# Second attention's keys and values projected during the first expert layer, a third bank for transposed exponentials, a shorter routing, and softmax denominators from a column of ones

**Trace summary.** How to read it: one execution, slowest core, us unless ns; L and a number is a source line. 1 busy time by engine, 2 the same in 40 slices (tenths; PEclk the granted TensorE clock), 3 DMA queues, 4 the chain that set the end, 5 groups by cost and what they waited for, 6 DMA issues and landing times. The chain is left out here.

```text
span 1090.7 us, 21291 instructions
## 1 busy us (share of the span) xinstructions
PE 791.0 (73%) x6374; PEld 503.6 (46%) x6375; DVE 758.1 (70%) x2468; ACT 568.5 (52%) x1479; POOL 466.0 (43%) x575
## 2 busy tenths in 40 slices
PE   2698888888883598750578888756349999999950
PEld 1233333333352243320245454435238999999940
DVE  7988878888158422257756777636977788788768
ACT  2046665667622444544468888842226556556522
POOL 5634443341021557743213232312245666667634
PEclk9769999999875769985779999978559999999985
DMA  7857765662015223342000000004912222222339
GB/s 248 178 113 160 138 118 117 130 133 45 3 59 193 64 79 94 99 146 87 8 15 23 16 23 9 1 1 173 417 60 70 90 91 89 89 87 93 89 123 306
DMA packets 106265, 111.18 MB, mean 102 GB/s; under 512 B 10448, under 2 KB 97376, under 8 KB 105440
## 3 DMA queue, kind: packets, MB, share of 16 engines
q1 hardware_dynamic: 91056, 76.46, 26.2%
q0 software_dynamic: 11520, 31.47, 9.3%
q10 hardware_dynamic: 3616, 2.36, 0.9%
HBM read 75.07 MB, written 35.19 MB: 101 GB/s over the span
## 5 line engine op out<-in xcount | busy, mean ns | idle before, releaser
L495 ACT ACTIVATE a_E<-a_psB 128x512 f32<-128x512 f32 x256 | 145.6, 597 | 94.5 <-PE a_psB L685 78.7
L550 DVE TENSOR_REDUCE a_nm<-a_psA 128x2 f32<-128x512 f32 x256 | 165.6, 686 | 34.4 <-PE a_psA L655 33.7
L1918 PE MATMUL L_t_psG<-L_t_xT,L_t_wtile 128*128 128x128 f32 x1280 | 159.5, 278 | 1.7 <-ACT L_t_xT L1682 1.7
L1918 PEld LDWEIGHTS L_t_psG<-L_t_xT,L_t_wtile 128*128 128x128 f32 x1280 | 153.9, 193 | 12.6 <-issue 10.5
L1652 POOL DMA_INDIRECT L_results<-L_t_y,L_target x120 | 119.2, 993 | 73.2 <-DVE L_t_y L1835 51.5
L1646 POOL DMA_INDIRECT L_t_x<-L_normed,L_source x120 | 116.6, 972 | 66.1 <-PE L_t_psX L1904 41.9
L685 PE MATMUL a_psB<-a_qstk,a_kstk 60*128 60x256 bf16 x512 | 96.2, 287 | 21.7 <-ACT a_E L495 20.0
L655 PE MATMUL a_psA<-a_kstk,a_qstk 60*128 60x256 bf16 x512 | 100.8, 297 | 3.4 <-DMA a_kstk<-a_stack 2.7
L961 ACT ACTIVATE a_E<-a_S,a_nmax 128x128 f32<-128x128 f32 x256 | 98.7, 392 | 0.0
L1709 ACT ACTIVATE L_t_wtile<-L_wup 128x1024 f32 x80 | 83.5, 1045 | 21.8 <-issue 12.6
L701 PE MATMUL a_psND<-a_E,a_vpad 128*32 128x256 f32 x1024 | 87.1, 415 | 9.8 <-issue 9.2
(11 more groups left out here) (253 smaller groups left out, 1792.3 us busy)
## 6 DMA issues: line engine op xcount, KB each, us to landing
L_t_rows<-L_results SPq DMA_DIRECT2D x24, 512.0 KB, 4.6
a_stack<-a_hi SPq DMA_DIRECT2D x32, 192.0 KB, 2.6
a_qstk<-a_stack SPq DMA_DIRECT2D x32, 192.0 KB
a_kstk<-a_stack SPq DMA_DIRECT2D x32, 192.0 KB
a_stack<-a_mid SPq DMA_DIRECT2D x32, 128.0 KB, 2.4
L_normed<-L_r_xn SPq DMA_DIRECT2D x2, 2048.0 KB, 8.3
L_wdown<-in_L_down SPq DMA_DIRECT2D x1, 4096.0 KB, 35.0
L_wup<-in_L_up SPq DMA_DIRECT2D x1, 3072.0 KB, 17.1
```

What stands on the lines that cost most here:

```text
L495: nc.scalar.activation(E[:, c % 8], psB[c % 2][:], ACT.Exp, scale=SCALE0).then_inc(b_exp, 1)
L550: nc.vector.tensor_reduce(nm[:, v, tt, 4 * k + e:4 * k + e + 3:2], score_bank(b, c)[:], AX.X, ALU.max, negate=True).then_inc(a_max, 1)
L1918: last = nc.tensor.matmul(psG[b.u][:, f * P:f * P + P], wtile[:, b.u % 2, k, f * P:f * P + P], xT[:, b.u % 2, k, :], start=(k == 0), stop= ...
```

**Old kernel.**

| what | before |
|---|---|
| time, median of 3 | 1091.83 us |
| profiled execution, its own time | 1092.65 us |
| its span in the trace | 1090.7 us |
| mean granted TensorE clock | 0.858 |
| busy: PE, DVE, ACT, POOL | 791.0, 758.1, 568.5, 466.0 us |
| second attention, 640 to 680 us: PE, DVE, ACT busy of 40 us; clock | 32.0, 28.3, 34.1; 1.0 |
| first routing, 340 to 380 us: clock | 0.64 |
| second routing, 751 to 760 and 772.7 to 802 us: clock | 1.0, 0.50 |
| DMA share, 16 to 24 us and 32 to 40 us | 1.05, 0.96 |
| POOL's multiply in the second routing, 128x320 | 0.72 us in most of its 16 |

**Computes.**

```python
# second cross attention (L1_xattn): 16 heads of 16, cond is the context (128 rows a batch)
q = _w8a8_linear(x, wq, bq)               # activations and weights rounded to 8 bits, per row
k = cond @ wk.T + bk
v = cond @ wv.T + bv
attn = softmax(q k^T / sqrt(16) + mask)   # mask per query and key
o = attn @ v
return _w8a8_linear(o, wo, bo)
# experts (L0_ffn: top 2 of 16, L1_ffn: top 4 of 16)
logits = x @ router ; top_val, top_idx = top_k(logits, K)
out = sum over chosen experts of weight * expert(x)
x = x + tanh(g) * part(layernorm(x))      # around each of the four parts
```

**Patch.** Keys and values of all 16 batches are made in the first expert layer: PE projects them into banks free at that moment, ACT moves them with the key's bias, and the value's bias is a matmul of a row of ones. The context is loaded whole in the first attention. Values are padded with a column of ones per head, so that the product with them carries the denominator; the accumulator of the exponentials goes. The product has a quarter of the heads in each column block, ACT moves it whole, and four transposes replace two. Three banks take transposed exponentials. The routing multiplies by block numbers on ACT, counts finished experts by a matmul, fills in half as many filler matmuls, and ends in fewer steps; the expert weights are loaded at its start.

```diff
@@ first attention, SP
+            sp.dma_start(keep.ctxT[:], a["ctxT"].rearrange("b (k p) t -> p b k t", p=P)).then_inc(keep.weights_loaded, 16)
@@
+class KeysAndValues:
+    def clear(self, group):
+        blocks = self.vpad[:, U * group:U * group + U].rearrange("p b h d -> p (b h) d")
+        self.nc.gpsimd.memset(blocks[:, :, HD1:HD1 + 1], 1.0)
+        self.nc.gpsimd.memset(blocks[:, :, HD1 + 1:32], 0.0).then_inc(self.cleared, 1)
+    def project(self, pe, keep, j, bank, after=None):
+        nc, KT = self.nc, D // P
+        if after is not None:
+            pe.wait_ge(self.moved, after + 1)
+        for o in range(KT):
+            for k in range(KT):
+                nc.tensor.matmul(bank[:, o * P:o * P + P], keep.wkT[:, k, o * P:o * P + P], keep.ctxT[:, j, k, :],
+                                 start=(k == 0), stop=(k == KT - 1))
+        for k in range(KT):
+            nc.tensor.matmul(bank[:, D:2 * D], keep.ctxT[:, j, k, :], keep.wvT[:, k, :], start=(k == 0), stop=False)
+        nc.tensor.matmul(bank[:, D:2 * D], keep.ones[0:1, :], keep.bvb[0:1, :], start=False, stop=True).then_inc(self.projected, 1)
+    def move(self, act, keep, j, bank):
+        nc = self.nc
+        act.wait_ge(self.projected, j + 1)
+        for k in range(D // P):
+            nc.scalar.activation(self.kT[:, j, k, :], bank[:, k * P:k * P + P], ACT.Identity, bias=keep.bk[:, k:k + 1])
+        act.wait_ge(self.cleared, j // U + 1)
+        nc.scalar.activation(self.vpad[:, j, :, 0:HD1], bank[:, D:2 * D].rearrange("p (h d) -> p h d", h=H1), ACT.Copy)\
+            .then_inc(self.moved, 1)
@@ second attention, ACT
-                    last = nc.scalar.activation(E[:, v, h, :], S[:, v, h, :], ACT.Exp, bias=nmax[:, v, h:h + 1], scale=-1.0,
-                                                accum_out=den[:, v, h:h + 1])
+                    last = nc.scalar.activation(E[:, v, h, :], S[:, v, h, :], ACT.Exp, bias=nmax[:, v, h:h + 1], scale=-1.0)
...
-                nc.scalar.activation(ET[:, 4 * c:4 * c + 4, :], psE[c % 2][:], ACT.Copy).then_inc(eT_ready, 1)
+                nc.scalar.activation(ET[:, 4 * c:4 * c + 4, :], psE[(4 * b.j + c) % EBANKS][:], ACT.Copy).then_inc(eT_ready, 1)
+            def evacuate_o(b):
+                act.wait_ge(av_done, b.after(4, 4))
+                if not known_first(b, 1):
+                    act.wait_ge(o_T, b.after(1, 0))
+                nc.scalar.activation(oT[:], psN[:], ACT.Copy).then_inc(o_ready, 1)
...
                     if more[2]:
                         exponents(b.ahead(2), c)
+                    if c == 0:
+                        evacuate_o(b)
@@ second attention, DVE: bias_kv and collect are gone; in quantise
+                heads = psO[:].rearrange("p (h w) -> p h w", h=H1)
+                nc.vector.reciprocal(rden[:], heads[:, :, HD1]).then_inc(den_inv, 1)
@@ second attention, PE: project_kv is gone
+            def weigh_values(b, c):
+                if c == 0 and not known_first(b, 1):
+                    pe.wait_ge(o_ready, b.after(1, 0))
+                pe.wait_ge(eT_ready, b.after(4, c + 1))
+                for i in range(4):
+                    h = 4 * c + i
+                    last = nc.tensor.matmul(psN[32 * i:32 * i + 32, c, :], vpad[:, b.j, h, :], ET[:, h, :],
+                                            start=True, stop=True)
                 last.then_inc(av_done, 1)
@@
-                for k in range(KT):
-                    last = nc.tensor.transpose(psO[:, k * P:k * P + P], oT[:, k, :], keep.ident[:])
+                for c in range(4):
+                    last = nc.tensor.transpose(psO[:, c * P:c * P + P], oT[:, c, :], keep.ident[:])
@@ routing, SP
+            sp.dma_start(cfg.wup[:], a[cfg.name + "up"]).then_inc(cfg.weights_loaded, 16)
+            sp.dma_start(cfg.wdown[:], a[cfg.name + "down"]).then_inc(cfg.weights_loaded, 16)
             sp.wait_ge(s_xn, NB)
             sp.dma_start(cfg.normed.rearrange("(b p) d -> p b d", p=P), xn[:]).then_inc(normed_written, 16)
-            sp.dma_start(cfg.wup[:], a[cfg.name + "up"]).then_inc(cfg.weights_loaded, 16)
-            sp.dma_start(cfg.wdown[:], a[cfg.name + "down"]).then_inc(cfg.weights_loaded, 16)
@@ routing, POOL: clears of the padded values; the multiply goes
-                nc.gpsimd.tensor_tensor(is_tile[:, b % MB, 2], is_tile[:, b % MB, 0],
-                                        block_nos[:, b, :].unsqueeze(2).broadcast_to([P, K, NT]), ALU.mult).then_inc(blocks_marked, 1)
@@ routing, ACT (kv only in the first)
+            if kv:
+                for j in range(2, 6):
+                    kv.move(act, keep, j, psKV[j % 2])
             act.wait_ge(numbered, 1)
             for b in range(NB):
                 act.wait_ge(marked, b + 1)
-                nc.scalar.activation(is_tile[:, b % MB, 1], is_tile[:, b % MB, 0], ACT.Copy, scale=number[:, 0:1])\
-                    .then_inc(tokens_marked, 1)
+                nc.scalar.activation(is_tile[:, b % MB, 1], is_tile[:, b % MB, 0], ACT.Copy, scale=number[:, 0:1])
+                for k in range(K):
+                    last = nc.scalar.activation(is_tile[:, b % MB, 2, k], is_tile[:, b % MB, 0, k], ACT.Copy,
+                                                scale=float(P * b + TOKENS * k))
+                last.then_inc(tokens_marked, 1)
+                if kv and b in (7, 11, 15):
+                    j = 6 + (b - 7) // 4
+                    kv.move(act, keep, j, psKV[j % 2])
@@ routing, PE
-            stay_awake(14)
+            if kv:
+                kv.project(pe, keep, 0, psKV[0])
+            stay_awake(6 if kv else 14)
...
-                stay_awake(1)
+                if b % 2 == 0:
+                    stay_awake(1)
...
+            if kv:
+                kv.project(pe, keep, 1, psKV[1])
+                kv.project(pe, keep, 2, psKV[0], after=0)
             pe.wait_ge(chosen_ready, 1)
...
+            pe.wait_ge(table_ready, 1)
+            nc.tensor.matmul(psT[0][0:1].rearrange("p k t -> p (k t)")[:, 0:NRUN], keep.ones_bf[0:NE, 0:1], past[:],
+                             start=True, stop=True).then_inc(table_counted, 1)
+            if kv:
+                for j in range(3, 6):
+                    kv.project(pe, keep, j, psKV[j % 2], after=j - 2)
             for b in range(NB):
                 pe.wait_ge(tokens_marked, b + 1)
...
+                if kv and b in (3, 7, 11):
+                    j = 6 + (b - 3) // 4
+                    kv.project(pe, keep, j, psKV[j % 2], after=j - 2)
@@ routing, DVE
+            step(nc.vector.tensor_tensor(ends[:], src[0:NE, :], keep.ident[0:NE, 0:NE], ALU.mult))
+            step(nc.vector.tensor_reduce(last_of[:], ends[:], AX.X, ALU.add))
+            nc.vector.tensor_scalar(past[:], run_no[:], last_of[:], None, ALU.is_ge).then_inc(table_ready, 1)
...
-            step(nc.vector.tensor_tensor(past[:], run_no[:].unsqueeze(2).broadcast_to([1, NRUN, NE]),
-                                         src[0:1, :].unsqueeze(1).broadcast_to([1, NRUN, NE]), ALU.is_ge))
-            step(nc.vector.tensor_reduce(run_sum[:], past[:], AX.X, ALU.add))
...
+            nc.vector.tensor_copy(padding[:], psI[:, 0, :])
+            step(nc.vector.tensor_copy(token[:], psI[:, 1, :]))
+            step(nc.vector.tensor_tensor(token[:], token[:], padding[:], ALU.add))
+            nc.vector.tensor_scalar(row_of[:], token[:], 1.0, 1.0, ALU.max, ALU.subtract)
+            step(nc.vector.scalar_tensor_tensor(padding[:], token[:], 0.0, pad_no[:], ALU.is_equal, ALU.mult))
+            nc.vector.tensor_scalar(cfg.source[:], row_of[:], TOKENS - 1, None, ALU.bitwise_and)
+            step(nc.vector.scalar_tensor_tensor(cfg.target[:], token[:], 1.0, padding[:], ALU.subtract, ALU.add))
@@ tiles of the first expert layer: PE (ACT moves at the same places)
+                keep.kv.project(pe, keep, 9, banks[2])
+                keep.kv.project(pe, keep, 10, banks[3])
...
+                pe.wait_ge(h_ready, FREE + NT)
+                for j in range(11, 14):
+                    keep.kv.project(pe, keep, j, banks[j - 11])
+                pe.wait_ge(keep.kv.moved, 14)
...
+                pe.wait_ge(swb_ready, 1)
+                keep.kv.project(pe, keep, 14, banks[0])
+                keep.kv.project(pe, keep, 15, banks[1])
```

More of the change, by code:

```diff
@@ L31 @@
 SCORE_BANKS = 3
+EBANKS = 3
 NE = 16
@@ L792, in _, with __init__ @@
             batch_by_batch(step)
+class KeysAndValues:
+    IN_ROUTE, IN_TILES = 10, 2
+    def __init__(self, nc, m):
+        self.nc = nc
+        self.kT = m.sb("kT", [P, NB, D // P, P])
+        self.vpad = m.sb("vpad", [P, NB, H1, 32])
+        self.cleared, self.projected, self.moved = m.sems("kv_cleared kv_projected kv_moved")
+    def clear(self, group):
[21 more added lines that the diff above has]
+            .then_inc(self.moved, 1)
 def attention1(nc, a, keep):
@@ L831, in attention1 @@
         psS = [m.psum(f"psS{i}", [P, 4, P]) for i in range(2)]
-        psE = [m.psum(f"psE{i}", [P, 4, P]) for i in range(2)]
```

(62 more changed lines are left out.)

108 lines of the change are left out of this document (37 added, 71 removed).

**Predicted.** ACT was taken to set the second attention's pace, joined after the change by a path over the engines at 9.3 us a batch. Terms: -25 - 7 + 6 + 4 + 2 = -20, giving 1071 us, range 1052 to 1089.

**After the run.** New time over old: 1.0198, so slower.

The changed kernel takes 1109.19 us, the median of four runs (1105.91 to 1115.37), against 1090.95 us for the kernel before, measured beside it. The ratio is 1.0198, with a 95% interval of 1.0152 to 1.0245: slower by 2.0%, where 1071 us was forecast. The profiled execution took 1115.37 us, the longest of the four; its span is 1113.6 us.

A forecast was written before the change was run, and what follows sets the result against it.

The forecast's parts named there:

- The attention's period: Second attention: 9.3 us a batch expected where ACT took 10.9; 25 us less with the shorter start.
- the chain over the engines: Second attention: path evacuate, weigh, transpose, quantise, turn, said to join ACT as the limit at 9.3 us a batch.
- ACT's exponentials: Second attention: 0.23 to 0.29 us each instead of 0.385 without the accumulator read, 1.5 to 2.5 us less a batch.
- What is paid in the first expert layer: First routing takes on nine projections: marking 12 us late in all, of which the shorter routing returns 6; net +6.
- the last projections: Projections of keys and values at the end of the first expert layer: 2 us more.
- The 2 MB load at the start: Keys' load queued before the first stacks, where DMA is already saturated: 4 us more.
- The second routing: Marking nearly unchanged (1.7 us against 1.77 a step); comparison and sum, shorter last chain, fewer filler matmuls: 7 us less.
- the two-buffer loop over DVE, ACT and PE: Second routing's marking steps: (1.25 + 1.4 + 0.7) / 2 = 1.7 us each, nearly no gain on 1.77.
- The strongest way to the other side: Latency chain holds the attention to 8 us gained, first routing and start lose 25: 1102 us; slower given 0.07.

**Why the prediction was wrong.**

The main cause of the measured outcome is that the second attention, out of which the work was taken, did not get faster, while the first expert layer, into which it was put, paid for it. The attention was forecast to gain 25 us and lost 8.0 (236.4 to 244.4 us), because a closed loop over PE, DVE and ACT set its pace, which the work taken out had hardly lengthened (11.06 us a batch before, 10.67 after at the full clock), and because the granted clock then fell to half once per batch (12.3 us). The added work cost some 16 us of the total: without the sixteen projections and their moves the kernel took 1095.48 us, ratio 1.0049 instead of 1.0198. The shorter second routing gave 7.3 us back.

**The attention's period, forecast 9.3 us, measured 12.3: the step that failed.** The prediction took ACT, 34.1 of 40 us busy, for what set the pace. It let the chain over the engines join ACT at 9.3 us without adding that chain up, and it had no term for the clock. Of the 3.0 us that were missed, the loop accounts for 1.4 and the clock for 1.6.

- The loop. Scores on PE, masking of eight heads on DVE (1.7 us), quantising (2.5 us), scaling and transposing the query, transposing and moving the exponentials, weighing the values, and again scores. The chain that the prediction named left out that the quantisation stands behind eight masked heads on DVE, and the query's scaling and transposition behind the quantisation. PE's timeline cuts it in two, in us per batch:

| kernel | scores to transposed query | from there to the next scores | batch |
|---|---|---|---|
| before, full clock | 6.2 | 4.9 | 11.06 |
| changed, full clock | 6.5 | 4.2 | 10.67 |
| changed, clock fallen for 3.4 us | 6.5 | 5.4 to 5.7 | 11.9 to 12.2 |
| changed, scores issued early, full clock | 6.8 | 2.8 | 9.68 |

The second row is a single batch, in the changed kernel without the projections in the first expert layer. So the loop was 11.06 us already before, and ACT, busy for 9.4 us of it, did not set the pace alone. All that the change took out of the attention, exponential sums, projections and three DVE instructions, shortened the loop by 0.4 us, as nearly all of it had lain beside the loop; the reciprocal of the denominators even came to lie on it (0.3 us). That it is the loop was shown by cutting it: with a batch's first scores issued before the last three quarters of the product with the values, the changed kernel took 1081.76 us, ratio 0.9964 (0.9922 to 1.0006), and a batch 9.68 us at the full clock. In the kernel before, the loop was read from its trace and not cut.

- The clock. Before, the granted clock was 0.99 in the steady stretch; after, 0.83, and at half once per batch. With the six matmuls of the projections put back as filler it was 0.99 again, the kernel took 1091.3 us instead of 1111.82 (each with two banks for the transposed exponentials), the second attention 227.4 us instead of 246.0 and a batch 10.92 us. The projections stood where PE otherwise waits for DVE's quantisation (1.4 us in each batch after the change). With the scores issued early, batches with a fall took 11.2 to 11.3 us and those without 9.68. The Trainium skill, in TensorE: Matmul & The Clock Gate, section "A second HAM failure mode: psum-queue depth-cycling", tells of a kernel in which short pauses between groups of matmuls were frequent enough to make the clock swing; by that rule the change had to count the pauses that it opened. The traces agree in part: with pauses of PE of 1.4, 0.8 and 0.6 us in each batch the clock stood at 0.83, and with the longest filled at 0.99. But in the kernel before with the projections cut to one short matmul, whose pauses were 1.1, 1.1, 0.7 and 0.6 us and in which PE was busy for 7.6 us a batch, as in the changed kernel at the full clock, the clock fell only in two of ten batches. So less work alone is not the whole of it. Which of the changed kernel's pauses tips the clock was not tried, nor whether the kind of PE's work matters (four transposes of the product instead of two).

**ACT's exponentials.** Right: 0.29 us apart instead of 0.385, 1.5 us a batch, the lower bound of the estimate. It bought next to nothing, as ACT was not what closed the period. In the steady stretch ACT's busy share fell from 85% to 70%, and its waits for PE rose.

**What is paid in the first expert layer: direction right, place and size wrong.** Forecast +6 for the routing, +4 for the start and +2 for the last projections; measured +4.3, +1.0 and, for the tiles and the stretch behind them, +17.2. The mis-sized term is the last: the projections at the end were put at 2 us in all. Five of them stand behind the last tile, 2.6 us of PE and 1.0 of ACT each. The first three hold back ACT's move of the attention's weights, which came 10.7 us after the last tile instead of 3.4; the other two hold back its scaling of the results, which stands behind them in program order and began 18.7 us after the last tile instead of 7.3. As only four buffers take the results, DVE stopped for 11.1 us. Without the projections the stretch was 23.5 us instead of 34.1. Two more projections ahead of the first tile were left out of the sum; the tiles took 6.1 us longer in the profiled pair, of which 3.0 went when all projections were taken out. The rest is not explained.

**The 2 MB load at the start.** The forecast 4 us came to 1.0 between two executions, and the start differs by more than that from one to another, so nothing is shown of it.

**The second routing.** Forecast -7, measured -7.3. With the multiply on ACT the two-buffer loop over DVE, ACT and PE takes 1.69 us a block, as the prediction worked out (1.7), against 1.77 before: DVE lost a stall of 0.5 us and got a wait of 0.79 us per two blocks. The stall was POOL's: a DVE instruction of 0.24 us took 0.76 when POOL multiplied beside it, and none does now. The Trainium skill, in GPSIMD Engine Reference, section "Specifications", lists POOL's SBUF interfaces as shared with VectorE, with contention for VectorE's instructions in a 2-port mode or with two SBUF inputs; the trace agrees that the two engines can hold each other up (0.76 us instead of 0.24), and does not show by which of the two.

**The range.** It began 19 us below the forecast and ended 18 above, 20 below the measured time. The strongest way to the other side was named, at 1102 us with a chance of 0.07 for slower: an attention that its latency chain holds and that gains only 8 us, and 25 us lost in the first routing and the start. The attention came to that with the clock restored by the filler (227.4 us, 9.0 less than before), and the first expert layer with the start lost 22.5, though behind the last tile more than in the routing; the fallen clock, which the prediction had not named, came on top. A chain whose length had not been added up deserved a larger chance.

**What to carry to other kernels.**

Before crediting work taken off a busy engine, follow one batch round the pipeline through every engine's program order and add up the closed loop; an engine that is busy for 85% of the time, as ACT here, can stand in a loop that is longer than its work, and its waits, short as they are, name it. Work that sits where TensorE otherwise waits may be paying for its clock: look at what the granted clock will do when it goes. Work moved elsewhere costs what stands behind it in program order (11.1 us more in one stretch here, against 2 forecast), not its own length.

**What the runs showed of the hardware.**

The granted clock went to half in spells of 3.4 us and longer in these traces; in the second attention one such spell added 1.2 to 1.6 us to a batch of 9.68 to 11.06 us. The first attention, which differs in the kernels by the one load at most, ended between 298.4 and 316.2 us in eight profiled executions; in the two latest of them (315.2 and 316.2) its end lay in a stretch of half clock that began at 277 and 279 us. Differences of 10 us between single executions of this kernel are therefore worth nothing, and only medians and the lengths of stages were compared.
